# Attention on one core: products with V in bursts, inverse totals turned beside them, and the mask of the last 128 columns added by TensorE

## The edit

Three things. GpSimd adds the mask to the first 1920 columns of a unit only, and for the last 128 TensorE accumulates identity x mask (bf16) into the scores in PSUM; the identity is cast to bf16 once. The product with V is left out in even slots, and in odd slots two quarters (eight key tiles) are done. The inverse totals are turned right behind the turn of the block's last head, three steps of TensorE's program earlier than before; VectorE takes the reciprocal between the two halves of its add, and no more at the end of the slot.

```diff
--- before.py
+++ after.py
@@ -367,6 +367,7 @@
 
                 dve.wait_ge(eye_ready, 1)
                 pair = lambda ap: ap.rearrange("p (n two) -> p n two", two=2)
+                link(nc.vector.tensor_copy(keep.eye_bf[:], keep.eye[:]))
                 for src, dst in ((g33, g33s), (keep.eye, eye_s)):
                     link(nc.vector.tensor_copy(pair(dst[:])[:, :, 0], pair(src[:])[:, :, 1]))
                     link(nc.vector.tensor_copy(pair(dst[:])[:, :, 1], pair(src[:])[:, :, 0]))
@@ -777,6 +778,7 @@
     GRP = 4
     LAG = 2
     PV_LAG = 6
+    POOLED = 15 * P
     T_BANKS = 3
     AHEAD = 3
     K_AT = (4, 7, 10)
@@ -898,7 +900,7 @@
                     pool.wait_ge(bias_loaded[u], (s // 2) * 16 + 16)
                     if h == 0:
                         pool.wait_ge(m_loaded[r % 2], (s // 2) * 16 + 16)
-                    nc.gpsimd.tensor_tensor(unit[u][:], unit[u][:], mask[r % 2][:], ALU.add).then_inc(unit_masked, 1)
+                    nc.gpsimd.tensor_tensor(unit[u][:, 0:POOLED], unit[u][:, 0:POOLED], mask[r % 2][:, 0:POOLED], ALU.add).then_inc(unit_masked, 1)
 
                 with pool.Fori(0, B * NHG) as g:
                     for r in range(NB):
@@ -913,13 +915,17 @@
                     n = s * HG + h
                     if h == 0:
                         pe.wait_ge(q_loaded[t], (s // 2) * 64 + 64)
+                        pe.wait_ge(m_loaded[t], (s // 2) * 16 + 16)
                     pe.wait_ge(k_loaded[h], g * 64 + 64)
                     for half in range(2):
                         pe.wait_ge(added[half], n + 1)
                         for c in range(2):
                             cols = slice(half * HALF + c * 512, half * HALF + (c + 1) * 512)
                             at = score_ps[half][:, c * 512:(c + 1) * 512]
-                            last = mm(at, qst[t][:, h, :], kst[par][h][:, cols], start=True, stop=True)
+                            by_pe = cols.stop > POOLED
+                            last = mm(at, qst[t][:, h, :], kst[par][h][:, cols], start=True, stop=not by_pe)
+                            if by_pe:
+                                last = mm(at[:, POOLED - cols.start:], keep.eye_bf[:], mask[t][:, POOLED:], start=False, stop=True)
                         last.then_inc(score_ready, 1)
 
                 def bank_for(s, idx):
@@ -961,15 +967,16 @@
 
                     if not end:
                         scores(s0 + j // HG, g, par, (j // HG) % 2, j % HG)
-                    m = j - LAG - HG
-                    if m % HG == 0 and not (begin and m < 0) and not (end and m >= 0):
-                        turn_inverse(s0 + m // HG, (m // HG) % 2)
                     m = j - LAG
                     if not (begin and m < 0) and not (end and m >= 0):
                         turn(s0 + m // HG, (m // HG) % 2, m % HG)
+                        if m % HG == HG - 1:
+                            turn_inverse(s0 + m // HG, (m // HG) % 2)
                     m = j - PV_LAG
                     if not (begin and m < 0) and not (end and m >= 0):
-                        weigh(s0 + m // HG, (m // HG) % 2, m % HG)
+                        if m % 2 == 1:
+                            for c in (m % HG - 1, m % HG):
+                                weigh(s0 + m // HG, (m // HG) % 2, c)
 
                 def pairs(g, par, first):
                     with pe.Fori(first, NB // 2) as it:
@@ -1085,8 +1092,12 @@
                     if m % HG == 0 and not (begin and m < 0) and not (end and m >= 0):
                         normalise(s0 + m // HG, (m // HG) % 2)
                     if not end:
-                        for half in range(2):
-                            add(s0 + j // HG, (j // HG) % 2, j % HG, half)
+                        add(s0 + j // HG, (j // HG) % 2, j % HG, 0)
+                    m = j - LAG - HG + 1
+                    if m % HG == 0 and not (begin and m < 0) and not (end and m >= 0):
+                        invert(s0 + m // HG, (m // HG) % 2)
+                    if not end:
+                        add(s0 + j // HG, (j // HG) % 2, j % HG, 1)
                     m = j - LAG
                     mine = []
                     if not (begin and m < 0) and not (end and m >= 0):
@@ -1097,9 +1108,6 @@
                         maximum(s0 + j // HG, (j // HG) % 2, j % HG)
                     for x in mine[1:]:
                         take(s0 + m // HG, (m // HG) % 2, m % HG, x, False)
-                    m = j - LAG - HG + 1
-                    if m % HG == 0 and not (begin and m < 0) and not (end and m >= 0):
-                        invert(s0 + m // HG, (m // HG) % 2)
 
                 for j in range(NU):
                     slot(0, j, True, False)
@@ -1745,6 +1753,7 @@
         scr.wo = k.dram("wo_parts", [2, D, D])
         keep = Names()
         keep.eye = k.sb(outer, "eye", [P, P])
+        keep.eye_bf = k.sb(outer, "eye_bf", [P, P], BF16)
         keep.eps5 = k.sb(outer, "eps5", [P, 1])
         with ExitStack() as front:
             sb = lambda *a: k.sb(front, *a)
```

## The program it belongs to

```python
q = (x @ Wq + bq).reshape(B, S, N_HEAD, HEAD_DIM).transpose(0, 2, 1, 3)
k = (x @ Wk + bk).reshape(B, S, N_HEAD, HEAD_DIM).transpose(0, 2, 1, 3)
v = (x @ Wv + bv).reshape(B, S, N_HEAD, HEAD_DIM).transpose(0, 2, 1, 3)
scores = jnp.einsum('bhqd,bhkd->bhqk', q / math.sqrt(HEAD_DIM), k)
scores = scores + attention_bias              # (2, 16, 2048, 2048) f32, 537 MB
scores = jnp.where(src_mask, -jnp.inf, scores.astype(jnp.float32))
probs = jax.nn.softmax(scores, axis=-1).astype(v.dtype)
ctx = jnp.einsum('bhqk,bhkd->bhqd', probs, v)
```

## Baseline

| | before |
|---|---|
| median of 3 executions | 4554.18 us (4553.17 to 4554.64) |
| the profiled execution: time, span | 4554.37 us, 4552.7 us |
| PE busy | 4220.9 us, 93% |
| DVE busy | 2765.2 us, 61% |
| ACT busy | 2198.9 us, 48% |
| POOL busy | 2650.4 us, 58% |
| data moved | 938.67 MB, 206 GB/s over the span |
| adding the mask (POOL) | 512 instructions, 4121 ns each, 2085.2 us |
| bias loads | 512 of 1024 KB |

### Profiler output for the unedited kernel

One profiled execution on the slowest core, in us unless ns is written; L12 is line 12 of the kernel. 1 busy time (PEld: TensorE's weight loads), 2 busy tenths in 40 slices (PEclk: granted clock), 3 DMA queues, 4 the chain that ended last, 5 costly groups with the idle time before them and its releaser, 6 DMA issues. The chain is left out here.

```text
span 4552.7 us, 102091 instructions
## 1 busy us (share of the span) xinstructions
PE 4220.9 (93%) x36474; PEld 3321.9 (73%) x36474; DVE 2765.2 (61%) x5394; ACT 2198.9 (48%) x3131; POOL 2650.4 (58%) x1000
## 2 busy tenths in 40 slices
PE   4687997999999999999999999669999999999997
PEld 1344885888888887888878888557777788787886
DVE  5554334888888888888878888554444433334433
ACT  3322113888888887888878888221111111111111
POOL 2033004999999999999999999550000034126312
PEclk9677998999999999999999999879999999999999
DMA  7445558999999999999999996760001012112100
GB/s 241 139 146 195 217 207 278 334 324 333 329 337 327 332 328 320 327 329 330 335 313 331 323 324 242 234 194 28 28 28 55 28 56 75 33 42 84 63 28 28
DMA packets 336617, 938.67 MB, mean 206 GB/s; under 512 B 43410, under 2 KB 141714, under 8 KB 266836
## 3 DMA queue, kind: packets, MB, share of 16 engines
q1 hardware_dynamic: 326884, 904.50, 58.0%
q0 software_dynamic: 9584, 32.25, 2.3%
HBM read 808.70 MB, written 127.93 MB: 206 GB/s over the span
## 5 line engine op out<-in xcount | busy, mean ns | idle before, releaser
L901 POOL TENSOR_TENSOR unit<-unit,mask 128x2048 f32<-128x2048 f32 x512 | 2085.2, 4121 | 327.4 <-DMA unit<-in_bias 319.1
L1056 DVE CUSTOM_DVE_ANT_0 unit<-score_ps,unit 128x1024 f32<-128x1024 f32 x1024 | 1213.3, 1223 | 384.8 <-PE score_ps L922 261.7
L999 ACT ACTIVATE unit<-unit,neg_max 128x2048 f32<-128x2048 f32 x512 | 1028.0, 2008 | 19.0 <-DVE neg_max L1063 19.0
L937 PE MATMUL turn_ps<-eye,unit 128*128 128x128 f32 x8192 | 1003.0, 276 | 1.2 <-ACT probs_t L1006 0.9
L937 PEld LDWEIGHTS turn_ps<-eye,unit 128*128 128x128 f32 x8192 | 906.7, 141 | 107.3 <-issue 46.6
L1006 ACT COPY probs_t<-turn_ps 128x512 f32<-128x512 f32 x1280 | 720.9, 585 | 276.9 <-PE turn_ps L937 276.9
L1543 PE MATMUL ff_fp<-ff_ht,w 128*128 128x512 f32 x3072 | 769.5, 399 | 36.3 <-DVE ff_ht L1650 17.0
L1555 PE MATMUL ff_acc<-w,ff_hid 128*128 128x512 f32 x3072 | 758.4, 396 | 0.0
L1543 PEld LDWEIGHTS ff_fp<-ff_ht,w 128*128 128x128 f32 x3072 | 577.6, 189 | 182.0 <-issue 24.0
L1555 PEld LDWEIGHTS ff_acc<-w,ff_hid 128*128 128x128 f32 x3072 | 576.9, 188 | 140.1
L922 PE MATMUL score_ps<-k_stack,q_stack 128*128 128x512 f32 x2048 | 619.4, 424 | 47.2 <-DVE part_max L1056 18.0
(11 more groups left out here) (200 smaller groups left out, 3109.6 us busy)
## 6 DMA issues: line engine op xcount, KB each, us to landing
unit<-in_bias SPq DMA_DIRECT2D x512, 1024.0 KB, 8.3
mask<-mask_dram SPq DMA_DIRECT2D x128, 512.0 KB, 6.5
q_stack<-q_dram SPq DMA_DIRECT2D x512, 64.0 KB, 4.2
k_stack<-k_dram SPq DMA_DIRECT2D x128, 256.0 KB, 7.8
mask_dram<-mask_bf SPq DMA_DIRECT2D x32, 512.0 KB, 3.6
x2t<-x2t_dram SPq DMA_DIRECT2D x16, 1024.0 KB, 7.6
q_dram<-qk_parts SPq DMA_DIRECT2D x32, 512.0 KB, 2.8
k_dram<-qk_parts SPq DMA_DIRECT2D x32, 512.0 KB, 2.7
```

The source lines that it names most:

```text
L901: nc.gpsimd.tensor_tensor(unit[u][:], unit[u][:], mask[r % 2][:], ALU.add).then_inc(unit_masked, 1)
L937: last = nc.tensor.transpose(at[:, kk * P:(kk + 1) * P], src[:, keys], keep.eye[:])
L999: nc.scalar.activation(unit[u][:], unit[u][:], ACT.Exp, bias=neg_max[:, u:u + 1], accum_out=total[:, t, h:h + 1]).then_inc(exp_done, 1)
L1056: nc.vector.tensor_tensor_reduce(out=unit[u][:, cols], in0=score_ps[half][:], in1=unit[u][:, cols], scale=1.0, scalar=LOWEST, op0=ALU.add, ...
```

## Forecast, written ahead of the run

Waits for TensorE's three turning banks were to set the end, instead of GpSimd: 17.4 us a block with bursts, 18.4 with the inverse, against 16.3, +270 us over 128 blocks, taken as +240; 4794 us, range 4620 to 4900.

## On the chip

New time over old: 1.0485, so slower.

| | before | after |
|---|---|---|
| median | 4554.68 us (4553.17 to 4556.98) | 4775.67 us (4769.81 to 4782.64) |
| ratio to before | | 1.0485, 95% interval 1.0472 to 1.0499 |
| the profiled execution's span | 4552.7 us | 4771.8 us |
| units between 1200 and 2800 us (GpSimd's adds) | 392, so 4.08 us each | 351, so 4.56 us each |

A forecast was written before the change was run, and what follows sets the result against it.

The forecast's parts named there:

- The bank: TensorE's odd-head turn: needs a bank ScalarE empties only after an exponential, so 3.9 us at least from the even turn.
- What bounds the kernel: Attention before the change: GpSimd sets the pace, 4.125 us a unit, about 16.3 us per four-unit block; TensorE close behind.
- GpSimd's gain: GpSimd's mask add: loses 1/16 of its columns, 0.25 us a unit, but does not set the end.
- the banks come free in time: Strongest opposing case, TensorE's turning banks: GpSimd's 3.85 us a unit shows fully, 128 us less, about 4430; faster given 0.14.
- The wait in the bursts: TensorE's turns: stands 0.8 us before odd turns; odd slot 4.8 us; a pair takes 8.7 us instead of 8.15.
- The inverse: Bank 1, emptied by VectorE behind both adds: 0.7 of 1.4 us wait remains, plus 0.4 product, about 1.0 more.
- The sum: All 128 blocks: 18.4 us each against 16.3, +270 us, taken as +240.
- overlapping waits: TensorE's waits across the blocks: part of them overlap, so +270 us is taken as +240.

## Looking back

### Why the prediction was right, and where a term of it was off

**The main cause.** With the products with V joined in odd slots, TensorE comes too early to the turns of heads 1 and 3 and stands there for ScalarE, twice a block, 0.8 to 0.9 us each. Three banks of PSUM serve four quarters, so the turn of head 1 (or 3) starts in the bank of the second quarter of head 0 (or 2), and ScalarE copies that quarter out only after an exponential of 2.0 us. Before, the product with one quarter of V, 1.0 us with its switch, lay in between and covered the wait. With the products with V in bursts and nothing else changed the kernel took 4757.34 us, 4.3% more than the kernel before (4560.95 us beside it); the whole change took 4775.67 us against 4554.68, 4.9% more. With the same bursts and an exponential over half the columns it took 4552.54 us, and the kernel without bursts and with that exponential 4554.63: with the wait gone, the bursts cost nothing that these runs can tell. The shorter exponential was tried with the bursts alone, not in the whole change.

**The bank is only part of that wait.** The exponential behind which the bank's copy stands is that of the very unit which TensorE turns next. In the changed kernel TensorE stands from 1514.08 us; the exponential ends at 1514.30 and the first copy out of the bank at about 1514.85, and the turn begins at 1514.91. So some 0.2 of the 0.83 us would be there with a free bank too, and with the bursts alone some 0.5 of 1.11. The prediction names only the bank; it had the end of the wait right. No run frees the bank without shortening the exponential, so this split rests on the timeline.

**What bounds the kernel: right.** The prediction took GpSimd to set the pace before, with TensorE just behind. GpSimd was idle for 8 of 1600 us and did 392 units in them, 4.08 us each (the 4.125 that the prediction gives for a unit is the mean length of the rows, which overlap a little; its 16.3 us a block are four times 4.08). Halving the exponential alone, which shortens ScalarE's work by 0.85 us a unit, changed the time by 0.1%.

**That GpSimd's gain would not be seen: right, though not only for the reason given.** GpSimd's add fell from 4.125 to 3.87 us. The Trainium skill, "GPSIMD Engine Reference", section "3.1 Elementwise — side-by-side cycle accounting", has a two-input add cost by the element, about 2.6 cycles; from that page's 1.2 GHz the estimate is 4.4 us for 2048 columns. The trace has 4.125, and 3.87 for 1920: in proportion, though both a little below such an estimate. The prediction put the lost gain down to the waits for the banks, and gave about 4430 us should the banks come free in time. But the mask alone, with TensorE taking over the last 128 columns and neither bursts nor the inverse moved, made the kernel slower: 4592.21 us, 0.65%. TensorE had less than 0.2 us of room in a slot, some of it taken by the inverse once a block, and its slot grew from 3.91 to 3.99 us. So the mask's part of the change didn't pay even where no turn waited for ScalarE.

**The wait in the bursts: right in place and size.** It was put at 3.9 us from an even to an odd turn and 4.8 from an odd to an even one. The trace after has 3.80 and 3.86, and 4.86 (5.1 in every second block, where TensorE's loop comes round).

**The inverse: the place right, the term too large.** The inverse goes into the bank of the second quarter of the turn just finished, which VectorE empties behind both adds; the new place is two steps earlier in TensorE's program, ahead of the product with V and of the next scores. The prediction gave it 1.0 us more a block, of which 0.7 were what it left of a wait of 1.4 (1.5 by its own rows) after TensorE had stood for ScalarE. The odd slot with the inverse is 0.51 us longer than the other (5.37 and 4.86 us), and TensorE's wait is 0.24 us on average. The step that failed was to take VectorE's adds in that slot as late as GpSimd's pace had them before. There VectorE had emptied the bank 3.52 us after the start of the turn (1515.57 to 1519.09). With the inverse and the mask changed but the products with V in every slot it was 2.91 us, with no wait for ScalarE ahead of it: VectorE is no longer held back by GpSimd. In the changed kernel it is 2.07 us (1514.91 to 1516.98); those last 0.84 us are the wait for ScalarE, which the prediction had taken off, and the 0.6 before them are what it had not. By itself the wait is as long as argued: with the inverse alone moved, 1.14 us, and 4673.73 us in all, 2.4% slower.

**The sum: inside the range, and closer than its working.** 18.4 us a block were added up, which is 270 us more; the 30 us taken off for overlapping waits were given no working. 17.89 us stand in the undisturbed block of the timeline, and the whole of those 0.5 us is the inverse's term. The mean of the window is 18.2, as it also holds the longer slot in every second block and the changes of head group, where TensorE's idle time before the scores is up to 8.6 us, at most 5.4 before. So a term that was too large and costs that the prediction didn't have stand against each other, and that the total, 240 us more against the measured 221, came so near is in part luck.

**The costs don't add.** Bursts, inverse and mask alone cost 196, 113 and 31 us against the runs of before beside them (4560.95 us), 340 together; the whole change 221. A wait for ScalarE gives VectorE time to empty the inverse's bank. For the same reason putting the products with V back in every slot gives back only part: 4703.35 us, still 3.1% above the kernel before, with 1.07 us of wait before the inverse in place of 0.24. So the bursts are the largest single cost, and undoing them alone doesn't mend the kernel.

In this kernel TensorE waits for the copy of a whole bank before it writes any of it. The Trainium skill, "PSUM — Partial Sum Buffer", section "PSUM bank collisions raise a hardware error", wants semaphores on PSUM by bank (and quadrant), not by address. No run here takes that guard away.

### What to carry to other kernels

Before moving work on an engine that looks full, list for each buffer it fills next who empties it and behind which long instruction, list when its next input is ready, and ask what the moved work was covering. Joining two short stretches to save switches of 0.2 us took away 1 us of cover and laid bare a wait of 0.8 to 0.9. And an engine that sets the pace is worth relieving only as far as the next one has room: here less than 0.2 us a slot, and the relief was paid for on that very engine: the mask alone made the kernel 31 us slower.

### What the runs showed of the hardware that was not expected

- A 128-column bf16 product between fp32 ones costs TensorE less than its rows suggest. It has 0.27 us of idle time before it, but the 16 weight loads of the turn behind it then take 1.75 us in place of 1.92, so the slot grows by about 0.1 us (3.91 to 3.99, with the mask alone changed).
- An fp32 128x2048 exponential on ScalarE took 2.008 us and one of 128x1024 took 1.154, so about 0.3 us of it don't depend on the length.
- Two quarters of V in a row take 1.69 us of weight loads against 2 x 0.81: joining them saves no more than the switches around them (0.17 to 0.20 us each).
